# Six return rows instead of four in the first expert layer, and ScalarE weighing half of the last token rows

## The chip, the cores and the metric

The kernel runs on one core of a Trainium2 chip. Its metric is the device time of one execution in microseconds. The engines are named as the profile names them: PE is TensorE, PEld its weight loads, DVE is VectorE, ACT is ScalarE, POOL is GpSimd and SP is SyncE; ACTq and SPq are DMA issues on the queues of ACT and SP.

## What is computed

Inputs are 2048 tokens of width 128 and a 2048x2048 adjacency matrix. Four blocks follow each other, each with a layer norm ahead and a residual behind. Cut to what matters:

```python
def _L0_ffn_ref(x, gate_w, gate_b, w1, b1, w2, b2, gamma, beta):
    gate_logits = x @ gate_w + gate_b
    topk_vals, topk_idx = jax.lax.top_k(gate_logits, K)       # K = 2 of E = 16 experts
    topk_w = jax.nn.softmax(topk_vals, axis=-1)
    h = jax.nn.relu(jnp.einsum('bsh,ehf->bsef', x, w1) + b1)  # F = 256
    expert_out = jnp.einsum('bsef,efh->bseh', h, w2) + b2
    sel = jnp.take_along_axis(expert_out, topk_idx[:, :, :, None], axis=2)
    y = x + jnp.sum(topk_w[..., None] * sel, axis=2)
    return layer_norm(y) * gamma + beta

x = x + _L0_gnn_ref(_layernorm(x), adj, L0_gnn_w)
x = x + _L0_ffn_ref(_layernorm(x), ...)                       # first expert layer
x = x + _L1_gnn_ref(_layernorm(x), adj, adj, ...)
x = x + _L1_ffn_ref(_layernorm(x), ...)                       # second: silu(x w1) * (x w2) @ w3
return x
```

In both expert layers an output row is the sum of two expert rows, each times the weight of its token and choice.

## The kernel before

**Tokens and slots.** The tokens lie as 16 tiles of 128 rows. In each expert layer POOL scatters every token row to the runs of its two experts in HBM (`dispatched`, line 520). A slot is 128 rows of one run; the main program has MAIN = 42 slots in a layer. `run_slots` writes out the steps of all slots by hand on each engine.

**One slot.** SP loads its rows (`slot_in`, line 425). PE turns them (line 1498). DVE copies the turned rows out of PSUM (line 1182) and writes in `early` where each row belongs (line 1184). PE multiplies by the first weights (line 1490), which ACT's queue has loaded (line 746). ACT applies the activation (lines 769 and 880). PE multiplies by the second weights (line 1479). The result is copied from PSUM to a ring of RING = 4 tiles, `slot_out`: by DVE in the first layer (`row_to_send`, line 1176) and by ACT in the second (line 760). POOL sends a tile of the ring back with an indirect DMA that puts every row in its token's place in `expert_out` in HBM (line 534). The engine that copies must wait, from the fifth slot on, until the DMA of four slots ago has landed (`row_out`, line 1175). In the first layer DVE also squares one 128x512 piece of the turned adjacency in most steps (line 1105) and ACT takes the tanh of it (line 715).

```python
def row_to_send(s, lo, i, h):
    ri, rh = rounds(i, h, DOWN)
    dve.wait_ge(down_done[0], s - DOWN + 1)
    if lo - DOWN >= RING:
        dve.wait_ge(row_out[0][rh], 16 * ri)
    V.tensor_copy(slot_out[:, rh, :], ...).then_inc(out_ready[0], 1)
```

**After the slots.** SP waits until all return DMAs have landed (line 435), then loads `expert_out` as token rows `tok` in groups (line 457): five groups in the first layer, four groups of four tiles (512 KB) in the second. DVE then does `combine` (line 1113): for each choice k and each tile t of the group one SCALAR_TENSOR_TENSOR of 128x128, row times its weight `wrow` plus the accumulator. A group of four tiles takes eight of them, with a wait of DVE on itself between k = 0 and k = 1. In the first layer the layer norms, the mixing of the second graph layer and so on follow. In the second layer `combine` is the last arithmetic: after each group SP stores four finished tiles of `xres` to the output (line 471). ACT has no work in that stage.

Of the kernel before, what the change touches and what calls it, by code (L numbers as in the profile page):

```python
# [19 lines left out]
def gnn_moe_gnn_moe_kernel(  # L20
# [25 lines left out]
    ALU = mybir.AluOpType  # L46
# [8 lines left out]
    GT = 4  # L55
# [16 lines left out]

    MAIN = K * N // P + E // 2 + 2
    RING = 4
    FH = F // P
    ROW = D + 2
    NOBODY = float(2 ** 20)
# [12 lines left out]
    with ctx:  # L90
# [3 lines left out]
        def sem(name):  # L94
            return ctx.enter_context(nc.semaphore(name))
# [74 lines left out]

        w3_1 = adjT[:, 0:2, :].rearrange("p a n -> p (a n)").rearrange("p (e h d) -> p e h d", e=E, h=FH)
        silu = adjT[:, 2, 0:2 * F].rearrange("p (b f) -> p b f", b=2)
        tok = [region[:, 0:2 * N].rearrange("p (t k d) -> p t k d", t=NT, k=K),
               adjT[:, 4:6, :].rearrange("p a n -> p (a n)").rearrange("p (t k d) -> p t k d", t=NT, k=K)]
        exact = region[:, 0:N]
# [100 lines left out]
        hidT_ready = pair("hidT_ready")  # L276
        down_done = pair("down_done")
        out_ready = pair("out_ready")
        row_out = [[sem(f"row_out{l}_{n}") for n in range(RING)] for l in range(2)]
        tok_in = [[sem(f"tok_in{l}_{g}") for g in range((NM, NG)[l])] for l in range(2)]  # L280
        combined = pair("combined")
        mix_stats = sem("mix_stats")
# [15 lines left out]
        exact_turned = sem("exact_turned")  # L298
        exact_used = sem("exact_used")
        stored = sem("stored")  # L300

        x_finished = pair("x_finished")
        x_free, x_row_in, x_up_w_in, x_row_turned, x_rowT_ready, x_early, x_up_done, x_silu, x_hidT_ready, \
# [60 lines left out]
        def rounds(i, h, back):  # L364

            return i + (h - back) // RING, (h - back) % RING
# [17 lines left out]
        def _(sp):  # L384
# [28 lines left out]
            def slots(l):  # L413
# [17 lines left out]
                if l == 0:  # L431
                    exceeded.append(sp.value_load(flag[0:1, 0:1], min_val=0, max_val=N))

                for h in range(RING):
                    sp.wait_ge(row_out[l][h], 16 * len(range(h, MAIN, RING)))

                def one_more(s, k):

# [38 lines left out]
        def _(pool):  # L477
# [49 lines left out]
            def return_rows(l):  # L527
                pool.wait_ge(slots_known[l], 1)

                def step(s, lo, hi, i, h, _):  # L530
                    if live(lo, hi, 0):
                        pool.wait_ge(early_ready[l], s + 1)
                        pool.wait_ge(out_ready[l], s + 1)
                        G.indirect_dma_start(  # L534
                            out=expert_out, out_offset=bass.IndirectOffsetOnAxis(ap=early[:, s:s + 1], axis=0),
                            in_=slot_out[:, h, :], in_offset=None, bounds_check=last_row,
                            oob_is_err=False).then_inc(row_out[l][h], 16)

                def carry(cell, signal):

                    G.tensor_tensor(carrier[:, cell:cell + 1], fill_rows[:, 0:1], fill_rows[:, 0:1],
                                    ALU.add).then_inc(signal, 1)

                def one_more(s, k):
                    pool.wait_ge(x_free, free_count(k, more))
                    pool.wait_ge(x_early, k + 1)
                    G.tensor_tensor(dest[:, 0:1], early[:, bass.ds(s, 1)], fill_rows[:, 0:1].bitcast(i32),
                                    ALU.add).then_inc(x_dest, 1)
                    pool.wait_ge(x_dest, k + 1)
                    pool.wait_ge(x_out_ready, k + 1)  # L550
                    carry(0, x_may_send)
                    G.indirect_dma_start(
                        out=expert_out, out_offset=bass.IndirectOffsetOnAxis(ap=dest[:, 0:1], axis=0),
                        in_=slot_out[:, 0, :], in_offset=None, bounds_check=last_row,
                        oob_is_err=False).then_inc(x_row_out, 16)
                    pool.wait_ge(x_may_send, k + 1)
                    pool.wait_ge(x_row_out, 16 * (k + 1))
                    carry(1, x_free)

                more.append(is_beyond(pool))  # L560
                run_slots(step, 0)
                with pool.If(more[-1] > 0):

                    for h in range(RING):
                        pool.wait_ge(row_out[l][h], 16 * len(range(h, MAIN, RING)))
                    carry(1, x_free)
                beyond_main(pool, more, one_more)
                with pool.If(more[-1] > 0):
                    done = SLOTS - MAIN
                    pool.wait_ge(x_free, free_count(done if l == 0 else more[0] * done + done, more))  # L570
                    carry(0, x_finished[l])
# [72 lines left out]
        def _(act):  # L644
# [249 lines left out]
                nc.scalar.copy(slot_out[:, 0, :], bank[6][:, 0:D]).then_inc(x_out_ready, 1)  # L894

            beyond_main(act, more, one_more1)


        @block.vector
        def _(dve):  # L900
# [4 lines left out]
            def run(ins):  # L905
                steps.inc(ins)
                steps.wait()
# [261 lines left out]
                                          xmoe[:, g * GT:(g + 1) * GT, 0:D], ALU.add))  # L1169

            def row_to_send(s, lo, i, h):
                ri, rh = rounds(i, h, DOWN)
                dve.wait_ge(down_done[0], s - DOWN + 1)
                if lo - DOWN >= RING:
                    dve.wait_ge(row_out[0][rh], 16 * ri)
                V.tensor_copy(slot_out[:, rh, :], bank[6 + (h - DOWN) % 2][:, 0:D]).then_inc(out_ready[0], 1)

            def row_arrived(l, s, lo, i, h):

# [153 lines left out]
            more.append(is_beyond(dve))  # L1333
            run_slots(step1, UP)
            beyond_main(dve, more, one_more1)
            for g in range(NG):
                combine(1, g, g * GT, GT, xres)


        @block.tensor  # L1340
# [393 lines left out]
```

## Time and profile before

| | us |
|---|---|
| median of 3 runs | 416.39 (415.64 to 416.73) |
| the profiled execution, its own time | 415.74 |
| span of the profiled execution (first to last instruction) | 414.0 |
| PE busy in the span | 310.2 (75%) |
| DVE busy | 271.9 (66%) |
| POOL busy | 207.3 (50%) |
| ACT busy | 187.0 (45%) |

The span is shorter than the device time by 1.74 us, which lie ahead of the first and behind the last instruction. The busy shares are averages over stages in which different engines are busy. The stages that the change touches are the slots of the first expert layer (from 145 to 209 us of the span) and the end (from 395 us on).

### The profile page before, as it was taken

Reading aid. Unit: us, or ns where it says so; the run is one execution under the profiler, and the core shown is the slowest. Engines: PE = TensorE matmul, PEld = TensorE weight load, DVE = VectorE, ACT = ScalarE, POOL = GpSimd, SP = SyncE. Lnnn points to the kernel's source line nnn. Section 1 sums busy time; section 2 is a strip of 40 time slices with the busy share of each in tenths; the row PEclk is TensorE's granted clock in tenths of the full one; section 3 lists DMA queues with packets and bytes.
Section 4 is the critical chain, followed back from the end, with each engine's and each line's share of the span. In section 5 each row is a group of like instructions: output and inputs, shape, how many; then the busy total and the mean of one; then the engine's idle time right before and its main releaser. Section 6 shows DMA issues by size and latency. Waiting matters only on the chain. (4 is left out here: it accounts for less than half of the span.)

```text
span 414.0 us, 7165 instructions
## 1 busy us (share of the span) xinstructions
PE 310.2 (75%) x1823; PEld 236.1 (57%) x1824; DVE 271.9 (66%) x1022; ACT 187.0 (45%) x420; POOL 207.3 (50%) x286
## 2 busy tenths in 40 slices
PE   3778999999942089898943998999941199999900
PEld 3665566547831088686741444446731199999800
DVE  4899884254787969788538897355887145555416
ACT  4789685452310049787752335524200044444400
POOL 3365164037747327777764331117767146766620
PEclk9989999999985569999985899999975599999955
DMA  8978562501103857675341039001168777887445
GB/s 277 424 310 329 203 212 73 141 0 47 52 26 93 123 145 199 192 199 166 89 142 66 0 109 299 0 0 39 54 172 197 157 238 259 265 269 260 151 147 162
DMA packets 50619, 65.05 MB, mean 157 GB/s; under 512 B 7348, under 2 KB 38497, under 8 KB 48528
## 3 DMA queue, kind: packets, MB, share of 16 engines
q1 hardware_dynamic: 31440, 38.51, 29.2%
q10 hardware_dynamic: 14400, 17.59, 14.0%
q0 software_dynamic: 4736, 8.47, 6.8%
q8 instruction: 16, 0.26, 0.3%
q14 instruction: 27, 0.22, 0.2%
HBM read 41.89 MB, written 12.94 MB: 132 GB/s over the span
## 5 line engine op out<-in xcount | busy, mean ns | idle before, releaser
L534 POOL DMA_INDIRECT expert_out<-slot_out,early x84 | 85.1, 1013 | 57.9 <-DVE early L1184 28.2
L1461 PE MATMUL bank<-adjT,xagg 128*128 128x512 f32 (+1 forms) x272 | 98.1, 501 | 0.6 <-ACT xagg L830 0.6
L520 POOL DMA_INDIRECT dispatched<-xmoe,pos x64 | 62.3, 974 | 30.7 <-issue 18.3
L1461 PEld LDWEIGHTS bank<-adjT,xagg 128*128 128x128 f32 x272 | 49.2, 192 | 27.0 <-issue 23.0
L1365 PEld LDWEIGHTS bank<-ident,region 128*128 128x128 f32 x256 | 33.6, 156 | 28.0 <-issue 24.1
L1365 PE MATMUL bank<-ident,region 128*128 128x128 f32 x256 | 37.6, 298 | 14.6 <-DMA region<-in_adj_dram 8.4
L1490 PE MATMUL bank<-slotT,adjT 128*128 128x128 f32 x336 | 45.7, 280 | 0.0
L1105 DVE SCALAR_TENSOR_TENSOR adjT<-adjT 128x512 f32<-128x512 f32 x64 | 42.0, 685 | 2.4 <-POOL shift L582 2.3
L715 ACT ACTIVATE adjT<-adjT 128x512 f32<-128x512 f32 x64 | 38.6, 626 | 8.1 <-DVE adjT L1105 7.4
L1490 PEld LDWEIGHTS bank<-slotT,adjT 128*128 128x128 f32 x336 | 42.1, 197 | 0.1
L948 DVE TENSOR_SCALAR_CACHE_REDUCE hbuf<-region 128x2048 bf16<-128x2048 f32 x16 | 36.5, 2279 | 8.0 <-DMA region<-in_adj_dram 7.3
L1498 PE MATMUL bank<-ident,slot_in 128*128 128x128 f32 x84 | 24.3, 289 | 22.8 <-DMA slot_in<-dispatched 22.6
L1320 DVE TENSOR_TENSOR hbuf<-adjT,bank 128x256 f32<-128x256 f32 x42 | 17.7, 421 | 30.8 <-ACT adjT L880 29.9
L769 ACT ACTIVATE hbuf<-bank,b1T 128x128 f32<-128x128 f32 x84 | 25.6, 355 | 19.8 <-PE bank L1490 19.8
L1479 PE MATMUL bank<-region,hbuf 128*128 x168 | 30.2, 305 | 5.4 <-ACT hbuf L769 2.5
L650 ACT ACTIVATE wide<-region 128x2048 bf16<-128x2048 f32 x16 | 30.9, 1933 | 5.7 <-DMA region<-in_adj_dram 5.7
L1182 DVE COPY slotT<-bank 128x128 f32<-128x128 f32 x84 | 23.9, 285 | 12.5 <-PE bank L1498 12.0
L1479 PEld LDWEIGHTS bank<-region,hbuf 128*128 128x128 f32 x168 | 22.8, 196 | 11.7 <-issue 9.9
L576 POOL TENSOR_SCALAR shift<-mv 128x4 f32<-128x4 f32 (+1 forms) x9 | 2.5, 277 | 52.2 <-DVE mv L932 52.2
L1490 PE MATMUL bank<-slotT,region 128*128 128x128 f32 x168 | 27.3, 288 | 0.0
L661 ACT COPY adjT<-bank 128x512 f32<-128x512 f32 x40 | 22.2, 597 | 9.6 <-PE bank L1365 9.4
L1479 PE MATMUL bank<-adjT,hbuf 128*128 x168 | 25.7, 276 | 0.6 <-DVE hbuf L1320 0.6
(174 smaller groups left out, 508.9 us busy)
## 6 DMA issues: line engine op xcount, KB each, us to landing
region<-in_adj_dram SPq DMA_DIRECT2D x16, 1024.0 KB, 6.1
adjT<-region ACTq DMA_DIRECT2D x42, 256.0 KB
slot_in<-dispatched SPq DMA_DIRECT2D x84, 65.0 KB
region<-in_L_ffn_w_dram ACTq DMA_DIRECT2D x42, 128.0 KB
region<-in_L_ffn_w_dram SPq DMA_DIRECT2D x2, 2048.0 KB, 11.4
adjT<-expert_out SPq DMA_DIRECT2D x4, 512.0 KB, 5.5
region<-expert_out SPq DMA_DIRECT2D x3, 512.0 KB, 6.6
expert_out<-slot_out,early POOLq DMA_INDIRECT x84, 3.1
```

The source lines that it names most:

```text
L520: G.indirect_dma_start(out=dispatched, out_offset=bass.IndirectOffsetOnAxis(ap=pos[:, k, t:t + 1], axis=0), in_=xmoe[:, t, :], in_offset=N ...
L534: G.indirect_dma_start(out=expert_out, out_offset=bass.IndirectOffsetOnAxis(ap=early[:, s:s + 1], axis=0), in_=slot_out[:, h, :], in_offse ...
L650: nc.scalar.activation(junkA, nat[:, t % RING, :], ACT.Copy, accum_out=deg[:, t:t + 1]).then_inc(deg_ready, 1)
L715: nc.scalar.activation(a, a, ACT.Tanh).then_inc(filtered, 1)
L769: last = nc.scalar.activation(hidT[:, b, f * P:(f + 1) * P], bank[2 + b][:, f * P:(f + 1) * P], ACT.Relu, bias=b1T[:, f, bass.ds(experts[s ...
L948: V.tensor_scalar(junkV, nat[:, r, :], 0.0, 0.0, ALU.is_gt, ALU.add, accum_out=nnz[:, t:t + 1]).then_inc(nnz_ready, 1)
L1105: V.scalar_tensor_tensor(out=a, in0=a, scalar=0.0, in1=a, op0=ALU.max, op1=ALU.mult).then_inc(squared, 1)
L1365: last = T.transpose(bank[4 + q][:, b * P:(b + 1) * P], nat[:, r, (q * GT + b) * P:(q * GT + b + 1) * P], ident[:])
L1461: product = T.matmul(sum_bank(u), xagg[:, j, :], adjT[:, j, t0 * P:(t0 + n) * P], start=(j == 0), stop=last)
L1479: last = T.matmul(bank[6 + b][:, 0:D], hidT[:, b, f * P:(f + 1) * P], w_down[:, bass.ds(experts[s - DOWN], 1), f, :], start=(f == 0), stop ...
L1490: last = T.matmul(bank[2 + b][:, f * P:(f + 1) * P], up_w[l][:, rh, f * P:(f + 1) * P], slotT[:, b, :], start=True, stop=True)
L1498: T.transpose(bank[h % 2][:, 0:P], slot_in[:, h, 0:D], ident[:]).then_inc(row_turned[l], 1)
```

## The change

- A constant OUT = 6. In the first expert layer the return tiles are six tiles in `region` (columns 1024 to 1791, which hold nothing else at that time) instead of the four of `slot_out`, with six semaphores. DVE waits for the landing of six slots ago. The second layer keeps its four.
- In the last stage group 0 stays as it was. In groups 1 and 3 ACT multiplies the k = 0 rows of the four tiles by their weights, in place, while DVE does the four k = 1 operations as before; then DVE adds the four weighed tiles with one TENSOR_TENSOR of 128x512. In group 2 ACT weighs both choices and DVE adds with two such operations.

```diff
     RING = 4
+    OUT = 6
...
+        row_to_return = [region[:, RING * F:RING * F + OUT * D].rearrange("p (r d) -> p r d", r=OUT), slot_out[:, :, :]]
...
-        row_out = [[sem(f"row_out{l}_{n}") for n in range(RING)] for l in range(2)]
+        row_out = [[sem(f"row_out{l}_{n}") for n in range((OUT, RING)[l])] for l in range(2)]
...
+        tok_weighed = sem("tok_weighed")
...
-                for h in range(RING):
-                    sp.wait_ge(row_out[l][h], 16 * len(range(h, MAIN, RING)))
+                for h, landed in enumerate(row_out[l]):
+                    sp.wait_ge(landed, 16 * len(range(h, MAIN, len(row_out[l]))))
...
+                        o = s % len(row_out[l])
                         G.indirect_dma_start(
                             out=expert_out, out_offset=bass.IndirectOffsetOnAxis(ap=early[:, s:s + 1], axis=0),
-                            in_=slot_out[:, h, :], in_offset=None, bounds_check=last_row,
-                            oob_is_err=False).then_inc(row_out[l][h], 16)
+                            in_=row_to_return[l][:, o, :], in_offset=None, bounds_check=last_row,
+                            oob_is_err=False).then_inc(row_out[l][o], 16)
...
             beyond_main(act, more, one_more1)
+            for g in range(1, NG):
+                act.wait_ge(tok_in[1][g], 16)
+                for k in range(K if g == 2 else 1):
+                    for t in range(g * GT, (g + 1) * GT):
+                        last = nc.scalar.activation(tok[1][:, t, k, :], tok[1][:, t, k, :], ACT.Copy,
+                                                    scale=wrow[:, k, t:t + 1])
+                    last.then_inc(tok_weighed, 1)
...
             def row_to_send(s, lo, i, h):
-                ri, rh = rounds(i, h, DOWN)
+                oi, o = divmod(s - DOWN, OUT)
                 dve.wait_ge(down_done[0], s - DOWN + 1)
-                if lo - DOWN >= RING:
-                    dve.wait_ge(row_out[0][rh], 16 * ri)
-                V.tensor_copy(slot_out[:, rh, :], bank[6 + (h - DOWN) % 2][:, 0:D]).then_inc(out_ready[0], 1)
+                if oi >= 1:
+                    dve.wait_ge(row_out[0][o], 16 * oi)
+                V.tensor_copy(row_to_return[0][:, o, :], bank[6 + (h - DOWN) % 2][:, 0:D]).then_inc(out_ready[0], 1)
...
-            for g in range(NG):
-                combine(1, g, g * GT, GT, xres)
+            def add_weighed(g, k, count):
+                rows = xres[:, g * GT:(g + 1) * GT, :]
+                dve.wait_ge(tok_weighed, count)
+                return V.tensor_tensor(rows, rows, tok[1][:, g * GT:(g + 1) * GT, k, :], ALU.add)
+
+            def combine_with_scalar(g, count):
+                dve.wait_ge(tok_in[1][g], 16)
+                for t in range(g * GT, (g + 1) * GT):
+                    steps.inc(V.scalar_tensor_tensor(out=xres[:, t, :], in0=tok[1][:, t, 1, :],
+                                                     scalar=wrow[:, 1, t:t + 1], in1=xres[:, t, :],
+                                                     op0=ALU.mult, op1=ALU.add))
+                steps.wait()
+                add_weighed(g, 0, count).then_inc(combined[1], 1)
+
+            combine(1, 0, 0, GT, xres)
+            combine_with_scalar(1, 1)
+            run(add_weighed(2, 0, 2))
+            add_weighed(2, 1, 3).then_inc(combined[1], 1)
+            combine_with_scalar(3, 4)
```

## Rows read from the trace of the kernel before

**Rows 1.** The chain that ended last (start us, us, what).
```profile
408.93 1.15 DVE xres L1113 x4
...
410.10 1.14 DVE xres L1113 x4
```

**Rows 2.** Waits from 148 to 207 us (waiter <- releaser: total us, times, longest).
```profile
DVE slot_out L1176 <- DMA expert_out<-slot_out,early: 7.4, 9, 1.7
```

**Rows 3.** POOL's timeline in that layer (start, us, engine, line, what [idle before <-releaser]).
```profile
150.95 1.00 POOL L534 DMA_INDIRECT expert_out<-slot_out,early  x1 [11.69 <-DVE slot_out L1176]
152.93 1.45 POOL L534 DMA_INDIRECT expert_out<-slot_out,early  x1 [0.99 <-DVE early L1184]
...
168.87 0.98 POOL L534 DMA_INDIRECT expert_out<-slot_out,early  x1 [0.30 <-issue]
171.10 1.03 POOL L534 DMA_INDIRECT expert_out<-slot_out,early  x1 [1.25 <-DVE early L1184]
...
207.91 0.98 POOL L534 DMA_INDIRECT expert_out<-slot_out,early  x1 [0.30 <-issue]
```

**Rows 4.** POOL's group from 148 to 207 us (busy us, mean ns | idle before, releasers).
```profile
L534 POOL DMA_INDIRECT expert_out<-slot_out,early x41 | 42.8, 1044 | 25.5 <-DVE slot_out L1176 17.2 <-issue 5.2 <-DVE early L1184 3.2
```

**Rows 5.** DVE's timeline around 170 and 187 us.
```profile
167.69 0.68 DVE L1105 SCALAR_TENSOR_TENSOR adjT<-adjT 128x512 f32<-128x512 f32 x1
170.05 0.29 DVE L1176 COPY slot_out<-bank 128x128 f32<-128x128 f32 x1 [1.68 <-DMA expert_out<-slot_out,early]
...
187.89 0.29 DVE L1176 COPY slot_out<-bank 128x128 f32<-128x128 f32 x1 [1.15 <-DMA expert_out<-slot_out,early]
```

**Rows 6.** Timeline from the last return to the first combine, all engines.
```profile
210.64 3.60 SPq L457 DMA_DIRECT2D region<-expert_out  x5
210.68 3.74 ACT L715 ACTIVATE adjT<-adjT 128x512 f32<-128x512 f32 x7
...
215.04 1.26 DVE L1113 SCALAR_TENSOR_TENSOR xagg<-region,wrow,xagg 128x128 f32<-128x128 f32 x4 [3.07 <-DMA region<-expert_out]
```

**Rows 7.** Timeline of the mixing, PE alone.
```profile
227.53 2.05 PE L1461 MATMUL bank<-adjT,xagg 128*128 128x512 f32 x2 [0.55 <-ACT xagg L830]
...
232.27 1.02 PE L1461 MATMUL bank<-adjT,xagg 128*128 128x512 f32 x2
```

**Rows 8.** Stretches of the mixing (us, busy of PE, PEld, DVE, ACT, POOL; PEclk; DMA share; GB/s).
```profile
223.00:230.40 7.40, 5.82 (x13) 3.03 (x13) 6.49 (x28) 2.46 (x6) 3.42 (x8) 0.50 0.00 0
230.40:241.00 10.60, 10.29 (x31) 4.80 (x30) 9.35 (x43) 3.78 (x9) 3.64 (x7) 1.00 0.00 0
```

**Rows 9.** Timeline from 395 us to the end, all engines.
```profile
397.68 2.04 SPq L457 DMA_DIRECT2D adjT<-expert_out  x4
401.71 9.53 DVE L1113 SCALAR_TENSOR_TENSOR xres<-adjT,wrow,xres 128x128 f32<-128x128 f32 x32 [9.43 <-DMA adjT<-expert_out]
404.06 7.58 SPq L471 DMA_DIRECT2D out_dram<-xres  x4
```

**Rows 10.** Line 457 in the last stage, groups 1 to 3: issues, then issue to landing.
```profile
L457 SPq DMA_DIRECT2D adjT<-expert_out x3: 487/495/508, 398.1 to 399.2; - x3
DMA to landing us min/median/max: 5.1/6.0/6.9
```

**Rows 11.** DVE group of a 128x512 addition (busy us, mean ns).
```profile
L975 DVE TENSOR_TENSOR xres<-bank,xres 128x512 f32<-128x512 f32 x3 | 2.1, 689 | 7.0 <-PE bank L1415 7.0
```

**Rows 12.** ACT's timeline: tiles of 128x128 with one and with two operands per partition.
```profile
102.31 0.37 ACT L685 ACTIVATE hbuf<-bank,dis 128x128 f32<-128x128 f32 x1
102.56 0.38 ACT L686 ACTIVATE hbuf<-bank,dis 128x128 f32<-128x128 f32 x1
...
270.17 1.65 ACT L695 ACTIVATE xmoe<-xres,shift,rstd 128x128 f32<-128x128 f32 x4 [1.94 <-POOL shift L582]
```

**Rows 13.** ACT's timeline at the start of the second layer's slots.
```profile
330.43 1.28 ACT L880 ACT_TABLE_LOAD   x1 [16.64 <-issue]
332.20 0.38 ACT L880 ACTIVATE adjT<-bank 128x256 f32<-128x256 f32 x1 [0.48 <-PE bank L1490]
```

More of the change, by code:

```diff
@@ L562, in return_rows @@
                 with pool.If(more[-1] > 0):
-                    for h in range(RING):
-                        pool.wait_ge(row_out[l][h], 16 * len(range(h, MAIN, RING)))
+                    for h, landed in enumerate(row_out[l]):
+                        pool.wait_ge(landed, 16 * len(range(h, MAIN, len(row_out[l]))))
                     carry(1, x_free)
```

## The prediction

> **What bounds the kernel now.** I read the chain of waits first. It names only the last stage: DVE's multiply-adds follow each other, four in 1.15 us and the next four 1.17 us after the first [rows 1]. The timeline of the end gives the whole: the first group lands at 401.71, 32 operations run without a gap until 411.24, and SP stores a group every 2.4 us (its first store goes out at 404.06) [rows 9]. ACT does nothing there. So the tail of the span is DVE's, and work taken off DVE there shortens it as long as nothing else is late.
>
> For the ring of return rows I read the waits of the first expert layer. DVE stood still before its copies nine times, 7.4 us in all, until a return DMA had landed [rows 2]. That looks like the prize. POOL's timeline says otherwise: it sends the 42 returns with a constant 0.30 us between one and the next, each 0.98 us long, so at best one in 1.29 us (the 41 in the window took 42.8 us) [rows 3, 4]. From the first start (150.95) to the last (207.91) are 56.96 us. 41 intervals of 1.29 are 52.89. What is above comes from three things: 0.69 us ahead of the second return (0.99 less 0.30), 0.95 us ahead of the fifteenth (1.25 less 0.30), and returns longer than 0.984 us, which the mean of 1.044 over 41 puts at 2.46 us. The three make 4.1, and 52.89 and 4.1 make 56.99. The stage that follows hangs on the last return: it starts at 207.91, SP issues the token loads at 210.64, and DVE combines from 215.04 [rows 3, 6]. So POOL bounds the layer, and DVE's waits matter only where they starve POOL.
>
> **The ring, 4 to 6.** It adds two semaphores for SP to wait on after the last slot; the last slot's number mod 6 is 5, so its wait is the last in the list and nothing waits behind it: nothing added. Nor does the copy's new target cost anything: same form, same engine, other columns. What is removed is the wait for a return of four slots ago. Of nine waits one reached POOL: DVE stood 1.68 us before its copy at 170.05, which ended at 170.34, and POOL, free at 169.85 and ready again 0.30 later, started at 171.10 [rows 3, 5]. Without that wait the copy could follow DVE's previous work (167.69 plus 0.68), over a microsecond earlier, and POOL would start at 170.15. Gain 0.95 us. The long wait at 187.89 (1.15 us) [rows 5] reached nobody: POOL had a backlog. The first 0.69 is from before any row is reused and stays. Whether the long returns (1.45 us is one) stay is not to be seen in a row: the one at 152.93 came before DVE had waited for any landing [rows 3], so I take 0 for them; the ends are 0 and all 2.46. The lower end for the ring is 0: POOL then waits for the next thing instead, PE's product.
>
> What lies behind moves with POOL: the loads, the combine, the mixing. ACT's seven remaining tanh pieces end at 214.42, 0.62 us before the combine [rows 6]; they wait for PE's and ACT's slots and not for POOL, and their products are wanted from 227 on [rows 7]. PE's clock does not move with it for certain. In the mixing the granted clock is 0.50 until 230.4, then 1.00, the upper of the two levels [rows 8]; two products took 2.05 us before that point and 1.02 after it [rows 7]. If the rise stays at its time in the span while the work comes 0.95 earlier, PE does 0.95 us more at half speed and loses about 0.5. If it comes with the work, nothing. I take nothing and keep -0.5 for the range.
>
> **The tail.** DVE loses 16 of the 24 multiply-adds of groups 1 to 3 (its k = 0 rows of groups 1 and 3, all of group 2) and gains four additions of 128x512. Price of one: 0.689 us with one operand in PSUM [rows 11]; here both lie in SBUF. Four multiply-adds cost 1.17. By DVE alone: groups 1 and 3 save 2.34 less (1.17 and 0.69), 0.48 each, group 2 saves 2.34 less 1.38, 0.96: 1.92 in all. But ACT must deliver. It waits for each group to land: issues at 398.1, about 398.7 and 399.2, landings 5.1, 6.0 and 6.9 us later, so 403.2, 404.7 and 406.1 [rows 10].
>
> Price of one weighing (128x128, SBUF to SBUF, one operand per partition): no such row. ACT takes a tile each 0.25 us with one such operand out of PSUM (0.37 long), and each 0.39 us with two such operands from SBUF ((1.65 less 0.49) by 3; 0.49 long) [rows 12]. I take the half of the difference, less a little: 0.29 apart, 0.39 long. A bare sum over both engines:
> - ACT, group 1: 403.2 to 404.5 (three times 0.29 and 0.39). Group 2 from 404.7: k = 0 done at 406.0, k = 1 at 407.1. Group 3 done at 408.3.
> - DVE, group 1: four multiply-adds from 404.1 to 405.3, addition to 406.0. Group 2: addition to 406.7; the second waits for ACT until 407.15, done at 407.85. Group 3: multiply-adds to 409.05, addition to 409.75 (ACT long done).
>
> Before, the end was at 411.24: gain 1.5 us, which is 1.92 less the 0.45 that DVE waits for ACT in group 2. At 0.39 per tile ACT's k = 1 rows come at 403.2 + 11 x 0.39 + 0.49 = 408.0, DVE ends at 410.6: gain 0.65. At 0.25 it ends at 409.45: gain 1.8. ACT's new waits hold up nothing: behind them are only later weighings, and DVE's last additions wait for those. The stores follow each group as before; the last has no other transfer beside it. I take 1.45.
>
> On ACT's price, the rows above bound it. The Trainium skill, ScalarE: Activation LUTs, What ACT_TABLE_LOAD costs, gives 186 ns plus 0.833 ns per element, 93 ns more for each [128,1] operand and 93 ns of overlap: an estimate of 386 ns and 293 ns apart, and a gain of 1.5. The row with two operands agrees with that form.
>
> **The sum.** 0.95 and 1.45 are 2.4 us. The profiled execution took 415.74, so it would take 413.35. The median of the runs, 416.39, lies 0.65 above it; the forecast for a median is 416.39 less 2.4, **414.0**.
>
> **Rivals.**
> - *ScalarE is the bound of the tail* (0.39 per tile, as its SBUF row has it). For: source and target are in SBUF. Against: that row has two operands. Gain 0.95 + 0.65 = 1.6: 414.8. A load of ACT's function table (1.28 us) would be no part of it: before the first silu it was over 0.49 us ahead of the instruction, in the time in which that one waited for PE [rows 13], and ACT is idle until 403.2.
> - *The ring gives nothing.* POOL's one hole depends on a slow landing in this execution, or the clock takes half of it back. Only the tail: 416.39 less 1.45, 414.9. With the slow ScalarE as well, 415.7: no change that can be told.
> - *POOL's long returns go too.* For: several stand near a wait of DVE. Against: 152.93. Gain 3.4 + 1.45: 411.5.
> - *Slower: more returns in flight stretch POOL's own instruction.* Here the long ones add 2.46 us over 41. DVE's waits hold back its traffic today; without them it runs ahead of POOL. A return of 1.45 costs 0.46 more than one of 0.98 [rows 3]. Eight more of these eat up the 3.65 us from the forecast to 0.3% slower; with twelve more the time is 414.0 + 5.5, 419.5. Against: POOL paces the issues, not DVE, and they come no closer than 1.29.
> - *The change doesn't do what it says*: with six tiles DVE could still wait. Then a landing would take over 7 us; the waits seen were below 1.7 with four.
>
> **From these to the numbers.** 0.3% (1.25 us) is about what a measurement of this kernel can tell from no change. Forecast 0.58 (faster); ScalarE bound 0.10 (0.08 faster, 0.02 same); ring nothing 0.13 (0.07 and 0.06, as 1.45 is near the limit); both 0.08 (same); long returns gone 0.06 (faster); slower 0.05. So faster 0.79, same 0.16, slower 0.05. Range: the low end takes the fast ScalarE (1.8), the hole (0.95) and about half of the long returns (1.3): 412.3. The high end takes the tail at 0.65 and a quarter of a microsecond of the ring: 415.5. Outside lie the slower case, part of both-nothing and part of the long returns.
>
> **What the profile would show.** Right: DVE's copies in the first layer with next to no wait on returns, POOL's starts 1.29 apart also around the fifteenth, and the last start 56.0 after the first; weighings 0.29 apart; one wait of DVE on ACT in group 2 of some 0.4; 8.0 us from the first multiply-add to the end of the last addition instead of 9.53. Wrong: POOL with a stretch of over 57 us; more returns above 1 us; the clock's rise later against the first product; weighings 0.39 apart or more; an addition of 128x512 above 0.7.

## The result and the profile after

Measured side by side, 20 executions each, the kernel before has a median of 416.2 us and the changed one of 414.19 us. The ratio is 0.9945 with a 95% interval of 0.9928 to 0.9963: 0.55% faster, 2.3 us (the two medians lie 2.0 apart, the two means 2.2). The forecast for the shown median was 414.0, a gain of 2.4. The executions of one kernel scatter by about 1 us (standard deviation 1.2 before, 1.0 after). The profiled execution took 414.68 us with a span of 412.9, only 1.1 us under the span before, so the stages have to be read one by one. (Return, copy and square are now lines 538, 1187 and 1116; the multiply-adds 1124 and 1355, ACT's weighing 905, the additions 1350, the mixing's product 1489, loads and stores 460 and 474.)

**The tail.** Timeline of the changed kernel from 395 us to the end (start, us, engine, line, what, idle before it and its releaser), which answers to [rows 9]:

```profile
398.15 2.04 SPq L460 DMA_DIRECT2D adjT<-expert_out  x4
402.15 2.32 DVE L1124 SCALAR_TENSOR_TENSOR xres<-adjT,wrow,xres 128x128 f32<-128x128 f32 x8 [9.36 <-DMA adjT<-expert_out]
403.67 1.28 ACT L905 ACTIVATE adjT<-adjT,wrow 128x128 f32<-128x128 f32 x4 [9.72 <-DMA adjT<-expert_out]
...
404.56 1.14 DVE L1355 SCALAR_TENSOR_TENSOR xres<-adjT,wrow,xres 128x128 f32<-128x128 f32 x4
405.18 3.61 ACT L905 ACTIVATE adjT<-adjT,wrow 128x128 f32<-128x128 f32 x12 [0.23 <-DMA adjT<-expert_out]
405.73 1.45 DVE L1350 TENSOR_TENSOR xres<-xres,adjT 128x512 f32<-128x512 f32 x2
407.72 0.69 DVE L1350 TENSOR_TENSOR xres<-xres,adjT 128x512 f32<-128x512 f32 x1 [0.54 <-ACT adjT L905]
...
409.50 0.69 DVE L1350 TENSOR_TENSOR xres<-xres,adjT 128x512 f32<-128x512 f32 x1
```

DVE starts at 402.15 and ends at 410.19: 8.04 us against 9.53. One wait on ACT stands in group 2, 0.54 us. ACT's twelve weighings in a row take 3.61 us, so with the last of them 0.38 long they are (3.61 - 0.38) / 11 = 0.294 us apart.

**The ring.** Waits of the first layer's slots on a return, and POOL's group of returns in the same stretch (busy us, mean ns, idle before), against [rows 2] and [rows 4]:

```profile
DVE region L1187 <- DMA expert_out<-region,early: 1.1, 1, 1.1
...
L538 POOL DMA_INDIRECT expert_out<-region,early x42 | 43.2, 1028 | 25.8 <-DVE region L1187 18.4 <-issue 5.8 <-DVE early L1195 1.6
```

DVE waits once, 1.1 us, where it waited nine times. The group gives a quick measure of POOL: 42 times (1028 less 984 ns) is 1.85 us that returns took above the usual 0.984. In the kernel before it was 2.46. POOL's timeline shows where (as [rows 3]):

```profile
152.68 0.99 POOL L538 DMA_INDIRECT expert_out<-region,early  x1 [12.63 <-DVE region L1187]
154.66 1.19 POOL L538 DMA_INDIRECT expert_out<-region,early  x1 [0.98 <-DVE early L1195]
...
166.46 1.49 POOL L538 DMA_INDIRECT expert_out<-region,early  x1 [0.30 <-DVE region L1187]
...
170.83 0.98 POOL L538 DMA_INDIRECT expert_out<-region,early  x1 [0.31 <-issue]
172.12 0.98 POOL L538 DMA_INDIRECT expert_out<-region,early  x1 [0.30 <-issue]
...
208.07 0.98 POOL L538 DMA_INDIRECT expert_out<-region,early  x1 [0.30 <-issue]
```

The 15th return, which had a gap of 1.25 us ahead of it, is at 172.12 with the common gap of 0.30. From the first start to the last are 55.39 us (56.96 before): 1.57 less. But the first return came at 152.68 instead of 150.95, so the last is no earlier (208.07 against 207.91). That delay is older than anything the change touches: PE turned the first slot's rows at 147.15 instead of 145.60, waiting for their landing.

**Behind the last return.** The stage up to the mixing, changed kernel:

```profile
209.05 5.09 POOL L630 TENSOR_TENSOR xres<-xres,beta 128x256 f32<-128x256 f32 x5
...
210.79 3.26 SPq L460 DMA_DIRECT2D region<-expert_out  x5
...
213.79 1.42 DVE L1124 SCALAR_TENSOR_TENSOR xagg<-region,wrow,xagg 128x128 f32<-128x128 f32 x4 [1.74 <-DMA region<-expert_out]
...
226.57 2.05 PE L1489 MATMUL bank<-adjT,xagg 128*128 128x512 f32 x2 [0.55 <-ACT xagg L834]
```

The loads go out 0.15 us later than before (210.79 for 210.64), but the first one landed 3.0 us after its issue, 4.4 before [rows 6]; so the combine begins 1.25 us earlier, and the first product 0.96 (it was 227.53, [rows 7]). Over the fourteen profiles of this case that landing took 2.7 to 4.4 us, 4.4 and 3.5 with four rows, 2.8 to 3.4 in the five with six that are compared below, and 2.9 with three; that the ring changes it is not shown. From first to last product the two kernels take the same: 72.66 us (226.57 to 299.23) and 72.68 (227.53 to 300.21), though the clock stayed low for 5.1 us of it instead of 2.9. Then the second layer: from its first turned row to its last return 67.01 us (328.63 to 395.64) against 65.95 (329.22 to 395.17). Stretches of its beginning, changed kernel first, then the kernel before (us; busy of PE, PEld, DVE, ACT, POOL; PEclk; DMA share; GB/s):

```profile
328.00:334.00 6.00, 5.21 (x23) 4.88 (x24) 1.65 (x8) 2.05 (x3) 0.00 (x0) 0.50 0.62 193
334.00:340.00 6.00, 6.00 (x55) 6.00 (x55) 2.94 (x12) 2.55 (x8) 3.11 (x4) 0.99 0.69 226
```

```profile
328.00:334.00 6.00, 4.71 (x25) 4.29 (x26) 1.58 (x7) 2.05 (x3) 0.00 (x0) 0.60 0.62 190
334.00:340.00 6.00, 6.00 (x56) 6.00 (x56) 3.19 (x13) 2.60 (x8) 3.39 (x4) 1.00 0.74 250
```

In the profile before, the clock rose some 2 us earlier after the first row (mean 0.60 in the first six microseconds, 0.50 in the other). So the pair of profiles adds up: the changed kernel lost 1.73 us ahead of the ring and 1.06 in the second layer's slots; it won 1.57 in the ring, 0.75 between the ring's last return and the second layer's first row, and 1.49 in the tail. That makes 1.02, and its last addition ends 1.05 us earlier (410.19 for 411.24). The losses lie where nothing was changed. The timed runs, not this pair, say what the change is worth.

### The profile page after: what moved, and what is told of

Read it like the earlier page. It is cut to its first block and busy times, and to the rows that moved or that the text cites. A ratio compares the mean times of both kernels' runs of the same rounds, so it can differ in the third digit from the quotient of the medians.

```text
span 412.9 us, 7167 instructions
## 1 busy us (share of the span) xinstructions
PE 314.4 (76%) x1823; PEld 238.8 (58%) x1824; DVE 270.4 (65%) x1010; ACT 191.7 (46%) x436; POOL 206.3 (50%) x286
## 5 line engine op out<-in xcount | busy, mean ns | idle before, releaser
L1489 PE MATMUL bank<-adjT,xagg 128*128 128x512 f32 (+1 forms) x272 | 99.2, 505 | 0.6 <-ACT xagg L834 0.6
L538 POOL DMA_INDIRECT expert_out<-slot_out,early x42 | 41.3, 983 | 33.6 <-DVE early L1195 23.7
L538 POOL DMA_INDIRECT expert_out<-region,early x42 | 43.2, 1028 | 25.8 <-DVE region L1187 18.4
L1526 PEld LDWEIGHTS bank<-ident,slot_in 128*128 128x128 f32 x84 | 12.7, 151 | 25.7 <-DMA slot_in<-dispatched 25.7
```

The costliest lines, as they stand in the source:

```text
L538: G.indirect_dma_start(out=expert_out, out_offset=bass.IndirectOffsetOnAxis(ap=early[:, s:s + 1], axis=0), in_=row_to_return[l][:, o, :], ...
L1489: product = T.matmul(sum_bank(u), xagg[:, j, :], adjT[:, j, t0 * P:(t0 + n) * P], start=(j == 0), stop=last)
L1526: T.transpose(bank[h % 2][:, 0:P], slot_in[:, h, 0:D], ident[:]).then_inc(row_turned[l], 1)
```

## Experiments

The kernel before was timed again beside each of three groups of experiments, each group on a chip of its own (medians 417.67, 415.5 and 417.78 us); so between groups only ratios are compared.

**1. Each half alone.** Six return rows with the tail of before:

```diff
-            combine(1, 0, 0, GT, xres)
-            combine_with_scalar(1, 1)
-            run(add_weighed(2, 0, 2))
-            add_weighed(2, 1, 3).then_inc(combined[1], 1)
-            combine_with_scalar(3, 4)
+            for g in range(NG):
+                combine(1, g, g * GT, GT, xres)
```

> The change's six return rows, with the tail as before. My theory (POOL paces the layer, the wait on a return matters only where it starves POOL): about 0.9 us less than before on average, 0 to 1.5; POOL's first to last return start 55 to 56.3 us, DVE's wait on returns under 2 us in all, tail 9.5 us as before. Rival (DVE's waits bound the layer): 5 us or more gained. Rival (the tail alone made the gain): ratio 1.000.

Measured: 417.54 against 417.67, ratio 0.9996 (0.9973 to 1.0019). POOL's group, no wait on a return left:

```profile
L537 POOL DMA_INDIRECT expert_out<-region,early x42 | 42.6, 1013 | 25.7 <-DVE region L1178 18.5 <-issue 6.1 <-DVE early L1186 1.0
```

The stretch of the returns (start of the first to start of the last) is 54.52 us, 2.4 shorter than before and shorter than the 55 to 56.3 expected, and the time hardly moves. Because that was odd it ran again:

> The six return rows alone once more, since the first time their gain was not told from zero (0.9996, 0.9973 to 1.0019). My theory (profiles: GpSimd's first to last return start 54.5 to 55.4 us with six, 56.3 and 57.0 with four): 1.0 to 1.6 us less than before, ratio 0.996 to 0.998. Rival (the gain is lost behind the layer): ratio 1.000.

Measured: 417.53 against 417.78, ratio 0.998 (0.9955 to 1.0005), stretch 54.21. By the ratios the two give -0.2 and -0.8 us, -0.5 in the mean, each uncertain by about one. That doesn't tell 0.95 from nothing, and it speaks against 1.8.

The new tail with four return rows (`OUT = 4`, the tiles of `slot_out`):

> Four return rows as before, with the change's tail. My theory: 1.5 us less than before (ratio 0.9965), 8.0 us from the first multiply-add to the end of the last addition, DVE waits on returns 5 to 9 us in the first layer. Rival (the ring made most of the gain): under 0.5 us less.

Measured: 416.28 against 417.67, ratio 0.996 (0.9933 to 0.9987), so 1.7 us. Wait and group of this kernel:

```profile
DVE slot_out L1187 <- DMA expert_out<-slot_out,early: 7.0, 7, 1.8
L538 POOL DMA_INDIRECT expert_out<-slot_out,early x42 | 43.0, 1024 | 27.5 <-DVE slot_out L1187 17.9 <-issue 6.4 <-DVE early L1195 3.2
```

The waits are back, seven of them, and the stretch is 56.26. POOL's holes are back too, at other places than in the kernel before: behind a wait of DVE of 1.04 us POOL stood 0.71 us longer than the common gap ahead of the sixth return, and behind one of 1.68 us 0.28 us ahead of the 28th. None stands ahead of the 15th. Its tail runs from 404.03 to 412.06: 8.03 us. The halves add up: 0.5 and 1.7 are 2.2, the whole is 2.3.

**2. Three return rows.** `OUT = 3`, all else as changed.

> The changed kernel with three return rows. My theory: a row is free again about 1.05 us plus the landing time (2.4 to 5 us, typically 3.3) after POOL's start, so three rows allow one return in about 1.45 us instead of 1.29: POOL's first to last start 59 to 63 us, 4 to 7 us slower than the changed kernel. Rival (the landing does not matter, one in 1.29 whatever the ring): no difference.

Measured: 424.75, ratio 1.0196 (1.0151 to 1.024). Its rows:

```profile
DVE region L1187 <- DMA expert_out<-region,early: 15.7, 20, 1.7
L538 POOL DMA_INDIRECT expert_out<-region,early x42 | 42.1, 1002 | 34.9 <-DVE early L1195 27.9 <-issue 7.0
```

The stretch is 62.94, inside what was expected. The time is not: by the ratios (1.0196 and 0.9945) it is some 10 us above the changed kernel, where 4 to 7 were expected. Against four rows on the same chip (416.28, 56.26) it is 8.5 us of time for 6.7 of stretch. Here POOL's stretch reaches the end, and the waits that reach POOL have grown steeply: its idle time above 0.30 a return (the stretch less 52.89 and less the excess of long returns) is 1.7 us with four rows and 9.3 with three. At the same time the returns are the shortest of all so far (1002 ns): more waits, fewer long returns. So long returns are not made by waits.

**3. Does a delay of POOL reach the end?** Two POOL operations of 128x256 on unused columns ahead of the returns of slots 34 and 35:

```diff
+                        if l == 0 and s in (34, 35):
+                            spare = region[:, 2048 + 256 * (s - 34):2304 + 256 * (s - 34)]
+                            steps.inc(G.tensor_tensor(spare, spare, spare, ALU.mult))
+                            steps.wait()
```

> The changed kernel with two more operations of GpSimd (128x256 tensor_tensor, about 1.0 us each, with a wait on each) ahead of the returns of slots 34 and 35 of the first layer; their result is not used. My theory (GpSimd paces the layer): from the first to the last return start 2.1 to 3 us more than in the changed kernel, 57 to 58.5 us. Rival (VectorE or TensorE paces it): the last start does not move, 54.5 to 55.5 us, since GpSimd would catch up.

POOL's timeline of it:

```profile
194.86 0.98 POOL L542 DMA_INDIRECT expert_out<-region,early  x1 [0.30 <-issue]
195.85 0.64 POOL L539 TENSOR_TENSOR region<-region 128x256 f32<-128x256 f32 x1
196.77 1.23 POOL L542 DMA_INDIRECT expert_out<-region,early  x1 [0.28 <-POOL region L539]
198.02 0.63 POOL L539 TENSOR_TENSOR region<-region 128x256 f32<-128x256 f32 x1
198.93 0.99 POOL L542 DMA_INDIRECT expert_out<-region,early  x1 [0.28 <-DVE region L1191]
```

The two intervals are 1.91 and 2.16 instead of 1.29 each, 1.49 us together (0.25 of it is the long return between them, for which see 4), and none of it is caught up: the six that follow are 1.27 to 1.29, and the stretch of 56.10 less 1.49 is 54.61, about what six rows give without the additions (54.2 to 55.4). The 57 us or more that were expected took an addition at 1.0 us, and it takes 0.64. POOL is the bound of this stage. (One execution, 413.72 us; it can't price 1.5 us.)

**4. Is DVE's lateness what makes returns long?** Four more multiplications of 128x512 in DVE ahead of the copies of slots 30 to 33 of the first layer:

```diff
+                if s in (34, 35, 36, 37):
+                    spare = region[:, 2048 + 512 * (s - 34):2560 + 512 * (s - 34)]
+                    V.scalar_tensor_tensor(out=spare, in0=spare, scalar=0.0, in1=spare, op0=ALU.max, op1=ALU.mult)
```

> The changed kernel with four more 128x512 operations of VectorE (0.6 us each, 2.4 us in all) ahead of its copies of the rows of slots 34 to 37; their result is not used. My theory: VectorE is some 3 us ahead of GpSimd by then, so GpSimd's first to last return start stays at 54.5 to 55.5 us. Rival (VectorE paces the layer): 57 us or more.

Measured: 413.52 us in one execution. DVE and then POOL around them:

```profile
192.33 0.70 DVE L1186 SCALAR_TENSOR_TENSOR region<-region 128x512 f32<-128x512 f32 x1
...
194.06 0.70 DVE L1186 SCALAR_TENSOR_TENSOR region<-region 128x512 f32<-128x512 f32 x1
```

```profile
192.45 1.43 POOL L538 DMA_INDIRECT expert_out<-region,early  x1 [0.31 <-issue]
194.19 1.43 POOL L538 DMA_INDIRECT expert_out<-region,early  x1 [0.30 <-issue]
195.91 0.98 POOL L538 DMA_INDIRECT expert_out<-region,early  x1 [0.30 <-issue]
```

POOL never waited for DVE's late copies; its gaps stay at 0.30. Yet the stretch is 56.08, outside the 54.5 to 55.5 expected and short of the rival's 57: three returns in a row grew to 1.42 and 1.43, 1.3 us together, and each began while one of the added operations ran. Less these 1.3 the stretch is 54.8. That pointed at the operations themselves, so I laid every return of every profile beside DVE's 128x512 operations. Two pairs of the kernel before, DVE's square and the return:

```profile
180.15 0.68 DVE L1105 SCALAR_TENSOR_TENSOR adjT<-adjT 128x512 f32<-128x512 f32 x1
...
196.89 0.68 DVE L1105 SCALAR_TENSOR_TENSOR adjT<-adjT 128x512 f32<-128x512 f32 x1
```

```profile
180.18 1.51 POOL L534 DMA_INDIRECT expert_out<-slot_out,early  x1 [0.30 <-DVE slot_out L1176]
...
196.94 1.49 POOL L534 DMA_INDIRECT expert_out<-slot_out,early  x1 [0.30 <-DVE slot_out L1176]
```

The square ends 0.65 us after the first return's start and 0.63 after the second's; the returns are 0.53 and 0.51 too long. In thirteen of the fourteen profiles of this case there are such squares, and there every return of the first layer above 1.0 us began beside one (or beside one of the added operations), and its excess is the rest of that operation less 0.13 us, within 0.03; the fourteenth profile is the next experiment's. A square that ends 0.72 us or more after the return's start lengthens none. That is about one that begins with the return or behind it; in a single case, with the even tail and the 36 matmuls of 7, a square that began 0.02 us behind the return and ended 0.71 behind its start lengthened it by 0.58.

Is it any DVE operation of that length? No: the first layer also has additions of 128x512 of which one operand lies in PSUM. In the changed kernel one of them runs when the last return (208.07, 0.98 long) starts, with 0.31 us to go:

```profile
207.69 0.69 DVE L1178 TENSOR_TENSOR xagg<-bank,xmoe 128x512 f32<-128x512 f32 x1 [0.22 <-PE bank L1610]
```

The same meeting stands in six more profiles, with 0.2 to 0.64 us to go, and the return is 0.98 or 0.99 each time. (The operation is another one too, a TENSOR_TENSOR.)

**5. The squares taken out.** The changed kernel without DVE's 38 squares of the first layer's slots; a write of one column stands in each one's place, so this kernel leaves out the squaring of those pieces:

```diff
-                    square_piece(piece(EARLY + s - FILTER_FROM))
+                    V.memset(piece(EARLY + s - FILTER_FROM)[:, 0:1], 0.0).then_inc(squared, 1)
```

> The changed kernel without the 38 squarings of VectorE beside the first layer's slots (a memset of one column stands in their place; what is left out is the squaring of those pieces). In ten profiles a return longer than 1.0 us began while such a squaring ran, and never otherwise: its excess is the rest of the squaring less 0.13 us. My theory (GpSimd's return waits for a VectorE operation with two operands in SBUF): no return above 1.1 us, none of the 1.7 us of excess; first to last start 53.0 to 53.8 us. Rival (the excess comes from the DMA traffic or from GpSimd itself): four to seven returns above 1.05 us as before.

Its waits and its group of returns:

```profile
DVE region L1187 <- DMA expert_out<-region,early: 6.0, 5, 1.7
...
L538 POOL DMA_INDIRECT expert_out<-region,early x42 | 41.4, 985 | 25.7 <-DVE region L1187 15.9 <-issue 6.1 <-DVE early L1195 3.8
```

985 ns in the mean, none above 1.0 us, and the stretch is 52.99: 41 intervals of 1.29 are 52.89. The five waits of DVE, up to 1.7 us, reached nobody. The second layer, in which ACT copies and DVE squares nothing, has 983 or 984 ns in every kernel. One execution took 415.42 us, so what was taken from POOL (2.4 us of stretch against the changed kernel) is not to be seen in its time; a single execution cannot show it.

**6. An even tail.** In every group ACT weighs k = 0 and DVE does k = 1 and one addition:

```diff
-            for g in range(1, NG):
+            for g in range(NG):
                 act.wait_ge(tok_in[1][g], 16)
-                for k in range(K if g == 2 else 1):
+                for k in range(1):
...
-            combine(1, 0, 0, GT, xres)
-            combine_with_scalar(1, 1)
-            run(add_weighed(2, 0, 2))
-            add_weighed(2, 1, 3).then_inc(combined[1], 1)
-            combine_with_scalar(3, 4)
+            for g in range(NG):
+                combine_with_scalar(g, g + 1)
```

> As the changed kernel, but every one of the four groups is split evenly: ACT weighs the k = 0 rows, DVE does the k = 1 multiply-adds and one addition. My theory (in the changed kernel DVE stands 0.54 us in group 2 for ACT, and group 0 is all DVE's): DVE never waits for ACT, 16 multiply-adds at 0.29 and four additions at 0.65 make 7.2 to 7.4 us from first to last against 8.04, so 0.7 us less than the changed kernel, 3.0 us less than before. Rival (the landing of the last group sets the end): no gain over the changed kernel.

Measured: 414.72, ratio 0.9934 (0.9906 to 0.9961). Its end:

```profile
402.84 1.28 ACT L905 ACTIVATE adjT<-adjT,wrow 128x128 f32<-128x128 f32 x4 [8.33 <-DMA adjT<-expert_out]
402.84 1.14 DVE L1355 SCALAR_TENSOR_TENSOR xres<-adjT,wrow,xres 128x128 f32<-128x128 f32 x4 [9.48 <-DMA adjT<-expert_out]
404.22 0.69 DVE L1350 TENSOR_TENSOR xres<-xres,adjT 128x512 f32<-128x512 f32 x1 [0.24 <-ACT adjT L905]
...
409.55 0.69 DVE L1350 TENSOR_TENSOR xres<-xres,adjT 128x512 f32<-128x512 f32 x1
```

7.40 us from 402.84 to 410.24, 0.64 less than in the changed kernel; DVE waits once, 0.24 in the first group.

> The even tail once more, on the same chip as the run with the 16 matmuls, as its control. Expected as the first time: 2.5 to 3 us less than before, ratio 0.993 to 0.994.

Measured: 414.83 against 417.78, ratio 0.9925 (0.989 to 0.996). Both are below the changed kernel's 0.9945, and the stage is shorter by its rows, but the intervals overlap: the even tail beats the kernel before for certain, and the changed one by 0.64 us in the trace only; in the time that is not shown.

**7. PE kept busy ahead of the slots.** The first slots of both layers run at the lower clock. 36 matmuls of 128x128 without use, right after the slots are known and ahead of the reads of PE's registers:

```diff
                 pe.wait_ge(slots_known[l], 1)
+                for _ in range(36):
+                    T.matmul(bank[7][:, 0:P], ident[:], ident[:], start=True, stop=True)
                 pe.wait_ge(down_w_in[l], 16)
```

> The changed kernel with 36 matmuls of 128x128 that nobody reads, on TensorE ahead of the slots of each layer, where it waits some 10 us for the first rows. My theory (what differs between the profiles behind the mixing is the time for which the first slots run at the lower granted clock, 3.6 to 5.9 us in the second layer): the clock is up at or before the first slot, the slots of the second layer take 64 to 65 us from the first turned row to the last return start instead of 66 to 68, and the time is 1.5 to 4 us less than the changed kernel's. Rival (the clock does not matter, rows and GpSimd pace the slots): no difference from the changed kernel.

> The even tail and the matmuls ahead of the slots together. My theory: the gains add, 0.7 us and 1.5 to 4 us less than the changed kernel: ratio to the kernel before 0.985 to 0.990. Rival (the matmuls gain nothing): ratio 0.993.

Measured: 425.97, ratio 1.0258 (1.0219 to 1.0297), and with the even tail 423.87, 1.0198 (1.0163 to 1.0234). Both are slower, by 1.6 to 3%, where a gain was expected. PE's timeline of the former (a matmul of f32 counts twice there) and three stretches:

```profile
135.75 10.26 PE L1530 MATMUL bank<-ident 128*128 128x128 f32 x72 [1.12 <-DVE slot_expert L1096]
152.09 0.66 PE L1526 MATMUL bank<-ident,slot_in 128*128 128x128 f32 x2 [6.08 <-issue]
```

```profile
135.00:140.00 5.00, 4.25 (x20) 4.25 (x21) 4.45 (x20) 0.00 (x0) 3.86 (x4) 0.51 1.26 157
140.00:150.00 10.00, 6.01 (x54) 5.82 (x53) 6.51 (x11) 0.00 (x0) 0.00 (x0) 1.00 0.53 105
150.00:157.00 7.00, 4.74 (x21) 4.33 (x22) 1.87 (x9) 1.25 (x4) 0.00 (x0) 0.51 0.21 53
```

The clock rose during them and was down again when the slots came. Between them and the first turned row PE stands for 6.08 us. The program reads the slots' experts into PE's registers there, and the trace has these reads (ns min/median/max, first and last start), in the run with the matmuls and in the changed kernel:

```profile
L349 PEldq TENSOR_LOAD <-slot_expert x2: 1631/3304/4976, 145.4 to 147.1; - x2
```

```profile
L349 PEldq TENSOR_LOAD <-slot_expert x2: 1845/3442/5039, 138.2 to 140.1; - x2
```

Behind the matmuls the second read ends at 152.0, and the first row is turned at 152.09. In the changed kernel it ends at 145.1, under the wait for the rows (12.31 us, until 147.15). The first row comes 4.9 us later in the first layer (152.09 for 147.15) and 10.7 later by the second (339.35 for 328.63), and the spans differ by the same 10.7 (423.6 and 412.9). 16 matmuls behind the register reads, with the even tail:

```diff
+                experts = all_slots(slot_expert, ENG.PE, E - 1)
+                for _ in range(16):
+                    T.matmul(bank[7][:, 0:P], ident[:], ident[:], start=True, stop=True)
+                run_slots(step, DOWN, experts)
```

> The even tail, and 16 matmuls of 128x128 that nobody reads on TensorE ahead of the slots of each layer, this time behind its register loads (in the run with 36 ahead of them, the first turned row came 6 us later, since the loads took their 6 us only after the matmuls). My theory (the clock rose 4 us after such matmuls began; the first slots of the second layer at the lower clock cost 1 to 2 us): first turned row not later than in the changed kernel, the second layer's slots 64.5 to 66 us from first turned row to last return start, 1 to 4 us less than the even tail alone. Rival (the clock falls back or rises no earlier): within 0.5 us of the even tail alone.

Measured: 419.03, ratio 1.0024 (0.9998 to 1.0049), 4.2 us above the even tail on the same chip (414.83), where a gain was expected. PE's rows:

```profile
145.48 6.50 PE L1532 MATMUL bank<-ident 128*128 128x128 f32 x32 [10.35 <-issue]
151.82 0.38 PE L1523 MATMUL bank<-ident,slot_in 128*128 128x128 f32 x2
```

They can only start at 145.48, 10.35 us behind PE's last work, when the reads are done, and run at the lower clock themselves, so the first row comes at 151.82, 4.7 us late. From there on the clock is 1.00 (in the second layer too), and the second layer's slots take 65.2 us (336.28 to 401.48) where the changed kernel's took 67.0 and those of the even tail on the same chip 66.8. So 1.6 to 1.8 us is an estimate of what the low clock costs there. It is not a clean one: with the low clock the slots took 65.9 to 68.2 us in this case's other profiles, and here the first rows had longer to land before PE wanted them. Buying the clock off in this way costs more in any case.

## Why the prediction was right, and what in it was not

**The tail: right, to a tenth.** Predicted 8.0 us, measured 8.04 and 8.03. ACT's price was taken between two rows as 0.29 apart and is 0.294, with 0.38 for one alone. The estimate from the Trainium skill, ScalarE: Activation LUTs, What ACT_TABLE_LOAD costs, was 293 ns apart and 386 long: the trace agrees. The two-SBUF addition costs 0.69 like the one with an operand in PSUM. The wait in group 2 is 0.54 where 0.4 to 0.45 was said. The tail alone is worth 1.7 us timed (0.5 to 2.8), predicted 1.45. The rival with a slow ScalarE is out, by 0.294 us from one weighing to the next.

**The hole ahead of the 15th return: right.** It is gone in all profiles with six rows. POOL's idle time above 0.30 a return was 1.6 us before (0.69 and 0.95) and 1.7 with the new tail alone, where the holes behind a wait stand ahead of the sixth and the 28th return: so it is no accident of one execution, as the rival *the ring gives nothing* feared, but its place is. With six rows it is 0.65 us in the changed kernel, 0.4 and 0 in the ring alone, 0.65 and 0.6 with the even tail. What is left is the gap ahead of the second return, which stays in four of the five, as predicted.

**The long returns: the step that failed, in a prediction that came out right.** "Whether the long returns (1.45 us is one) stay is not to be seen in a row" is wrong. It was to be seen, had POOL's timeline been laid beside DVE's. The return at 152.93, the one used against the rival that they go with the waits, started 0.11 us after a square had (152.82, 0.68 long): that square is why it is long. The kernel without the squares has five waits on landings and no long return, so a wait alone makes none. What a wait can do is move DVE's phase against POOL's. With three rows 18 of the squares end 0.14 or 0.15 us after a return's start, too early to hold it up by more than 0.02. The excess with four rows was 2.46 and 1.7 us, with six 1.85, 1.2, 1.55, 1.3 and 1.1: on the mean 2.1 and 1.4. The term taken as 0 is therefore about 0.7, with a spread as big as itself; the three kernels with useless matmuls, also with six rows, have 1.6, 1.6 and 1.9, which would make it 0.5. From two profiles with four rows it is not told from nothing. The rival *long returns go too* is false as a mechanism: their going with the waits would have left none. So is the *slower* one: more returns in flight did not stretch POOL's instruction.

**The ring's worth: smaller in time than in the trace.** Five profiles with six rows (the changed kernel, the ring alone twice, the even tail twice) have a stretch of 54.8 us on the mean, the two with four 56.6: 1.8 less, where 0.95 was predicted. From the first return's start to the first multiply-add of the tail the five take 249.4 us on the mean and the two 250.6: 1.2 less. Timed, the ring gives 0.5, uncertain by about 0.7. I looked for the missing microsecond behind the last return. POOL's five operations of 128x256 there end 6.07 us after its start (213.98 before, 214.14 in the changed kernel). With four rows the combine began after them, 7.13 us (before) and 6.21 (tail alone) behind the last return; with six it mostly begins ahead of their end, and its four operations then take 1.42 to 1.60 us instead of 1.26. In four of the five profiles it ends 7.14 us after the last return, in the fifth 7.39, with four rows 8.39 and 7.47. So this is a new floor, of POOL against DVE, but no loss. What is lost is 0.15 us right after, where two operations with `rstd` take 0.76 for 0.61 in all five. The rest stays open. The first return, which the change can't move, starts anywhere from 150.5 to 154.1 us in the profiles without useless matmuls, and such a spread hides a microsecond in any single one.

**The clock in the mixing: the fear was idle.** Its rise did come later against the first product (5.1 us after it, 2.9 before), as the prediction's list of wrong signs has it, and the products took 72.66 us as against 72.68. What is slow at first is made up inside the stage: in all fourteen profiles it takes 74.9 to 75.2 us from the start of its first product to the start of its very last. Taking nothing for it in the forecast was right, the -0.5 kept for the range was not needed.

So 2.4 was predicted, and 2.3 was measured. The tail gave a bit more than its term and the ring a bit less, each within what can be told. For the ring the closeness is partly luck: its stretch shrank by nearly twice the term, in part by fewer long returns, whose cause the prediction had not seen; in the time only about half of the term shows, and neither run of the ring alone is told from 0.

## What to carry to other kernels

Lay the timelines of two engines side by side before calling a duration's spread unexplained: one instruction's odd lengths can be another engine's operation. A ring's waits on the busiest engine count only where they reach the bound; ask for each one who stood idle behind it. When an idle engine can take half of a short last stage, split every group the same way: it needs the same prices and leaves no group in which one engine must wait for two rounds of the other (worth 0.64 us here by the trace, too little for the timed runs to tell).

## What the runs showed of the hardware

- A POOL indirect DMA that begins while DVE runs a SCALAR_TENSOR_TENSOR of 128x512 with two operands in SBUF is held until that is over: 1.51 us instead of 0.98, its excess being the rest of DVE's operation less 0.13 us, in 13 profiles. None is held in the profile without such operations (mean 985 ns), and none by a TENSOR_TENSOR of 128x512 that has one operand in PSUM (0.98 with 0.31 us of it to go). This is the rule of the Trainium skill, SBUF — State Buffer, Who interferes with whom: a DVE instruction with two SBUF inputs contends with a GpSimd instruction that reads SBUF, and the first one keeps the shared ports for its whole length. The trace agrees where DVE comes first, for an instruction that reads a list of row numbers in SBUF. It does not where POOL's indirect DMA comes first: 414 squares began while a return was under way, and each took 0.68 to 0.70 us.
- The other direction shows for POOL's additions: DVE's four multiply-adds of the first combine take 1.42 us instead of 1.26 when they begin 0.35 us before POOL's operations of 128x256 have ended, 1.60 when they begin 0.52 before.
- A POOL indirect DMA of 128 rows costs 1.29 us of POOL, 0.98 and a gap of 0.30, and an operation put between two of them hides in none of the 0.30: 0.64 and 0.28 stand in its place.
- Matmuls put ahead of a program's register reads on PE delay them: the two reads of the slots' experts, 1.63 and 4.98 us long, began at 145.4, at the end of 10.26 us of useless matmuls, and at 138.2 without them.
